# Writing and reading back the parts of keys and queries one part at a time

## The diff under test

The one write becomes three of 128 KB, each issued when its part is made and counted on a semaphore of its own (`kout[i]`, `qout[i]`). The reads of part `i` wait for write `i` alone and are issued part by part. Whoever writes a part again waits for the write of that part in the batch before, and the queries' part 1 gets a semaphore `qp1_s` for its write. Sizes and tables stay as they are.

```diff
--- before.py
+++ after.py
@@ -349,8 +349,8 @@
         mx3, sc3, q3 = count("mx3"), count("sc3"), count("q3")
         mv_s, rstd_s, x1_s, xb_s = (count(n) for n in ("mv_s", "rstd_s", "x1_s", "xb_s"))
         kt_s, kh_s, kr_s, kp1_s, kparts = (count(n) for n in ("kt_s", "kh_s", "kr_s", "kp1_s", "kparts"))
-        qs_s, qr_s, qh_s, qparts = (count(n) for n in ("qs_s", "qr_s", "qh_s", "qparts"))
-        kout, qout = count("kout", 16), count("qout", 16)
+        qs_s, qr_s, qh_s, qp1_s, qparts = (count(n) for n in ("qs_s", "qr_s", "qh_s", "qp1_s", "qparts"))
+        kout, qout = ([count(f"{n}{i}", 16) for i in range(3)] for n in ("kout", "qout"))
         kst_in, qst_in = count("kst_in", (len(PARTS_K) + 1) * 16), count("qst_in", len(PARTS_Q) * 16)
         mhi_s, max_in, pv_s = count("mhi_s"), count("max_in", 2 * 16), count("pv_s", 2)
         mv2_s, rstd2_s, x2_s, xh_s = (count(n) for n in ("mv2_s", "rstd2_s", "x2_s", "xh_s"))
@@ -419,22 +419,26 @@
 
             def put(g, n, parts, made, gone):
 
+
                 if g >= 2:
                     sp.wait_ge(*(kst_in, qst_in)[n].at(g - 2))
-                sp.wait_ge(*made.at(g))
-                sp.dma_start(scr[g % 2, n].rearrange("i (c p) t -> p (i c) t", p=P),
-                             parts[:, :, :, :].rearrange("p i c t -> p (i c) t")).then_inc(gone.sem, 16)
+                for i in range(3):
+                    sp.wait_ge(*made[i].at(g))
+                    sp.dma_start(scr[g % 2, n, i].rearrange("(c p) t -> p c t", p=P), parts[:, i]).then_inc(gone[i].sem, 16)
 
             def kput(g):
-                put(g, 0, kpart, kparts, kout)
+                put(g, 0, kpart, (kh_s, kp1_s, kparts), kout)
 
             def qput(g):
-                put(g, 1, qpart, qparts, qout)
-
-            def stack(g, dst, n, which, arrived):
-                for s, i in enumerate(which):
-                    sp.dma_start(dst[DH * s:DH * (s + 1), :, :],
-                                 scr[g % 2, n, i].rearrange("(d h) t -> d h t", d=DH)).then_inc(arrived.sem, 16)
+                put(g, 1, qpart, (qh_s, qp1_s, qparts), qout)
+
+            def stack(g, dst, n, which, gone, arrived):
+                for i in range(3):
+                    sp.wait_ge(*gone[i].at(g))
+                    for s, part in enumerate(which):
+                        if part == i:
+                            sp.dma_start(dst[DH * s:DH * (s + 1), :, :],
+                                         scr[g % 2, n, i].rearrange("(d h) t -> d h t", d=DH)).then_inc(arrived.sem, 16)
 
             def kget(g):
                 if g >= 2:
@@ -442,19 +446,17 @@
                 if g == 0:
                     sp.wait_ge(mask_out, 16)
                     sp.wait_ge(st_k, 1)
-                sp.wait_ge(*kout.at(g))
                 sp.dma_start(k_st[g % 2][R_MASK:R_MASK + 1, :, :],
                              mscr[g * T:(g + 1) * T].rearrange("(o t) -> o t", o=1)
                              .unsqueeze(1).broadcast_to([1, H, T])).then_inc(kst_in.sem, 16)
-                stack(g, k_st[g % 2], 0, PARTS_K, kst_in)
+                stack(g, k_st[g % 2], 0, PARTS_K, kout, kst_in)
 
             def qget(g):
                 if g >= 2:
                     sp.wait_ge(*ringB.filled(g - 2, "exp3.1"))
                 if g == 0:
                     sp.wait_ge(st_q, 1)
-                sp.wait_ge(*qout.at(g))
-                stack(g, q_st[g % 2], 1, PARTS_Q, qst_in)
+                stack(g, q_st[g % 2], 1, PARTS_Q, qout, qst_in)
 
             def maxrow(g):
                 sp.wait_ge(*ringB.emptied(g, "max"))
@@ -599,7 +601,7 @@
 
             def kparts_(g):
                 if g >= 1:
-                    pool.wait_ge(*kout.at(g - 1))
+                    pool.wait_ge(*kout[2].at(g - 1))
                 pool.wait_ge(*kp1_s.at(g))
                 pool.tensor_tensor(kpart[:, 2], krest[:, :, :], kpart[:, 1], ALU.subtract).then_inc(kparts.sem, 1)
 
@@ -834,8 +836,8 @@
                      "gate0": lambda g: gate(g, 0), "gate1": lambda g: gate(g, 1),
                      "sqT": sqT_,
                      "w:rope": angles, "w:bqk": qk_bias, "kT": keys, "v": values, "q": queries,
-                     "kp": lambda g: first_part(g, kt_s, kt1, kpart, kout, kh_s), "x1T": x1T_,
-                     "qp": lambda g: first_part(g, qr_s, qt1, qpart, qout, qh_s), "max": max_high,
+                     "kp": lambda g: first_part(g, kt_s, kt1, kpart, kout[0], kh_s), "x1T": x1T_,
+                     "qp": lambda g: first_part(g, qr_s, qt1, qpart, qout[0], qh_s), "max": max_high,
                      "pv1": lambda g: weighted(g, 0), "pv3": lambda g: weighted(g, 2), "oT": oT_, "x2T": x2_high,
                      "out": finish}
             for c in range(KT // 2):
@@ -1380,6 +1382,7 @@
             def k_parts(g):
                 if g >= 1:
                     dve.wait_ge(*kparts.at(g - 1))
+                    dve.wait_ge(*kout[1].at(g - 1))
                 dve.wait_ge(*kh_s.at(g))
                 dve.tensor_tensor(krest[:, :, :], kt1[:, :, :], kpart[:, 0], ALU.subtract).then_inc(kr_s.sem, 1)
                 dve.wait_ge(*kr_s.at(g))
@@ -1395,10 +1398,12 @@
 
             def q_parts(g):
                 if g >= 1:
-                    dve.wait_ge(*qout.at(g - 1))
+                    dve.wait_ge(*qout[1].at(g - 1))
+                    dve.wait_ge(*qout[2].at(g - 1))
                 dve.wait_ge(*qh_s.at(g))
                 own.settle(dve.tensor_tensor(qrest[:, :, :], qt1[:, :, :], qpart[:, 0], ALU.subtract))
-                own.settle(dve.tensor_scalar(qpart[:, 1], qrest[:, :, :], 1.0, None, ALU.mult))
+                dve.tensor_scalar(qpart[:, 1], qrest[:, :, :], 1.0, None, ALU.mult).then_inc(qp1_s.sem, 1)
+                dve.wait_ge(*qp1_s.at(g))
                 dve.tensor_tensor(qpart[:, 2], qrest[:, :, :], qpart[:, 1], ALU.subtract).then_inc(qparts.sem, 1)
 
             def score_largest(g, un):
```

## The program it belongs to

```python
x = layernorm(x + attn_ref(x))          # gated recurrence, 4 chunks of 64, and a gated FFN
# cross-attention, queries from x, keys and values from ctx
Q = rope((x @ Wq.T + bq).reshape(b, s, H, D).transpose(0, 2, 1, 3))
K = rope((ctx @ Wk.T + bk).reshape(b, s, H, D).transpose(0, 2, 1, 3))
V = (ctx @ Wv.T + bv).reshape(b, s, H, D).transpose(0, 2, 1, 3)
scores = jnp.einsum('bhqd,bhkd->bhqk', Q, K) / sqrt(D)
scores = jnp.where(mask == 0, neg_inf, scores)
attn = softmax(scores)
x = layernorm(x + jnp.einsum('bhqk,bhkd->bhqd', attn, V).reshape(b, s, E) @ Wo.T + bo)
# three +-1 layers, 512 (x and -x) -> 1024 -> 1024 -> 256
x = layernorm(x + binary_ffn(x))
```

## Baseline

| | before |
|---|---|
| median of 3 runs | 890.84 us (889.0 to 891.39) |
| the profiled execution's own time | 888.45 us |
| its span, first to last instruction | 886.7 us |
| TensorE matmul busy | 800.9 us, 90% |
| TensorE weight loads busy | 626.3 us, 71% |
| VectorE busy | 642.4 us, 72% |
| ScalarE busy | 549.2 us, 62% |
| GpSimd busy | 296.9 us, 33% |
| share of the chain that ended last: PE, DVE, ACT, DMA | 61%, 16%, 9%, 4% |
| granted TensorE clock | 0.998 |
| reads of `scr` into `k_st`, median from issue to landing | 4.5 us, 96 of 128 KB |
| reads of `scr` into `q_st`, the same | 4.3 us, 96 of 128 KB |
| writes of `kpart` and of `qpart` to `scr`, the same | 2.8 us and 2.7 us, 16 each of 384 KB |

### Profiler output for the unedited kernel

One profiled execution on the slowest core, in us unless ns is written; L12 is line 12 of the kernel. 1 busy time (PEld: TensorE's weight loads), 2 busy tenths in 40 slices (PEclk: granted clock), 3 DMA queues, 4 the chain that ended last, 5 costly groups with the idle time before them and its releaser, 6 DMA issues.

```text
span 886.7 us, 17907 instructions
## 1 busy us (share of the span) xinstructions
PE 800.9 (90%) x6856; PEld 626.3 (71%) x6890; DVE 642.4 (72%) x1224; ACT 549.2 (62%) x917; POOL 296.9 (33%) x476
## 2 busy tenths in 40 slices
PE   1687899999999999999999999999999999998986
PEld 1444477877877787877878777877777787876665
DVE  6658486886959596886959595977869595966442
ACT  4644857657494847667584848567584948573432
POOL 7753314152333324151433324151423334141001
PEclk9999999999999999999999999999999999999999
DMA  9033332415042332316042433415061423223000
GB/s 298 13 66 66 67 67 51 71 31 115 14 105 41 79 66 56 78 32 114 14 109 36 80 66 56 84 42 98 14 125 21 89 44 63 59 50 72 1 13 25
DMA packets 52517, 57.47 MB, mean 65 GB/s; under 512 B 7856, under 2 KB 48848, under 8 KB 49360
## 3 DMA queue, kind: packets, MB, share of 16 engines
q1 hardware_dynamic: 52432, 56.31, 30.0%
HBM read 39.24 MB, written 16.79 MB: 63 GB/s over the span
## 4 chain that ended last, share of the span: by engine, by line
PE 61%; DVE 16%; ACT 9%; DMA 4%; issue 4%; POOL 3%; SPq 1%; DVEq 0%; ACTq 0%; POOLq 0%
PE bankC L1118 18%; PE bankA L1053 6%; PE bankC L1102 6%; PE bankA L987 6%; PE slotB L1021 6%; PE slotB L1040 5%; PE bankA L922 5%; DMA q_st<-m_lo 4%; DVE u L1304 2%; ACT pr L794 2%; PE bankA L903 2%; DVE bn L1359 2%; ACT sqT L682 2%; ACT L794 2%; POOL rstd L574 2%
## 5 line engine op out<-in xcount | busy, mean ns | idle before, releaser
L1118 PE MATMUL bankC<-h0h,w 128*128 128x256 f16 x1024 | 233.7, 273 | 0.6 <-DVE h0l L1452 0.5
L1118 PE MATMUL bankC<-h0l,w 128*128 128x256 f16 x1024 | 233.3, 272 | 0.0
L1408 DVE TENSOR_REDUCE nmax<-slotB 128x4 f32<-128x1024 f32 x128 | 150.7, 1216 | 1.8 <-PE slotB L1021 0.3
L794 ACT ACTIVATE pr<-slotB 128x1024 f32<-128x1024 f32 x128 | 127.5, 1028 | 13.3 <-PE slotB L1040 13.0
L1118 PEld LDWEIGHTS bankC<-h0h,w 128*128 128x128 f16 x1024 | 99.9, 98 | 15.2 <-issue 1.2
L1118 PEld LDWEIGHTS bankC<-h0l,w 128*128 128x128 f16 x1024 | 100.1, 98 | 14.2
L1040 PE MATMUL slotB<-q_st,k_st 99*128 99x256 bf16 x512 | 74.7, 274 | 13.4 <-DMA q_st<-m_lo 11.2
L573 POOL TENSOR_SCALAR rstd<-mv 128x2 f32<-128x2 f32 x48 | 9.3, 193 | 215.6 <-DVE mv L1362 214.5
L1021 PE MATMUL slotB<-k_st,q_st 97*128 97x256 bf16 x512 | 76.7, 272 | 4.2 <-DVE nmax L1408 2.5
L1040 PEld LDWEIGHTS slotB<-q_st,k_st 99*128 99x128 bf16 x512 | 43.9, 97 | 38.3 <-DMA q_st<-m_lo 15.9
L1102 PE MATMUL bankC<-xh,w 128*128 128x256 f16 x256 | 57.8, 273 | 14.3 <-DVE xl L1446 13.7
(11 more groups left out here) (206 smaller groups left out, 1752.0 us busy)
## 6 DMA issues: line engine op xcount, KB each, us to landing
k_st<-scr SPq DMA_DIRECT2D x96, 128.0 KB, 4.5
q_st<-scr SPq DMA_DIRECT2D x96, 128.0 KB, 4.3
scr<-kpart SPq DMA_DIRECT2D x16, 384.0 KB, 2.8
scr<-qpart SPq DMA_DIRECT2D x16, 384.0 KB, 2.7
x<-in_x SPq DMA_DIRECT2D x16, 256.0 KB, 3.7
cT<-in_ctxT SPq DMA_DIRECT2D x16, 256.0 KB, 2.7
out<-x SPq DMA_DIRECT2D x16, 256.0 KB, 2.2
pr<-in_k SPq DMA_DIRECT2D x1, 1024.0 KB, 9.6
```

The lines of the kernel that those rows point to most:

```text
L794: act.activation(pr[i % 2][:, c, :, :].rearrange("p h s -> p (h s)"), slotB[ringB.slot(g, name)][:, :], ACT.Exp, scale=DH ** -0.5).then_in ...
L1118: ins = pe.matmul(bankC[ringC.slot(g, name)][:, e * T:(e + 1) * T], w_1[:, i // 2, (2 * m + e) * P:(2 * m + e + 1) * P], (h0h, h0l)[i % 2] ...
L1408: dve.tensor_reduce(nmax[:, hg * HG * NT + n:(hg + 1) * HG * NT:NT], slotB[ringB.slot(g, name)][:, :].rearrange("p (h s) -> p h s", s=S), ...
```

## A guess before measuring

The prediction took TensorE, busy for 90% of the span at the full clock, to bound the kernel. Its terms, -0.5 + 0.5, summed to no change: 890.6 us, between 888.0 and 893.0.

## Measured

About level: a run takes 0.26% less time than it did.

| | before | after |
|---|---|---|
| median of 20 runs each | 891.24 us (889.0 to 894.2) | 888.67 us (887.01 to 892.25) |
| ratio after to before, 95% interval | | 0.9974 (0.9963 to 0.9985) |
| profiled execution's own time | 888.45 us | 890.78 us |
| its span | 886.7 us | 889.0 us |
| its granted TensorE clock | 0.998 | 0.994 |

The change makes the kernel faster by 0.26%, about 2.3 us of 891 (the interval is 1.3 to 3.3 us). The two profiled executions stand the other way round: the one of before is among the fastest of its kernel, the one of after among the slower of its own, so their spans are not to be compared, only what happens at one place.

A forecast was written before the change was run, and what follows sets the result against it.

The forecast's parts named there:

- the change acts only where TensorE waits for the stacked copies: At the first score product: earlier copies shorten the kernel only where TensorE waits for them, at most 1.5 us.
- the reads start earlier: Queries' reads in a middle batch: first near 411 us instead of 413.86, copies landing some 2 to 3 us sooner.
- the gain was put at 0.5 us: First score product's unnamed wait: earlier copies worth 0 to 1.5 us in all, entered in the sum as -0.5.
- a loss of 0.5 us: Row of maxima, with the keys' first write following it: 0 to 2 us in all, +0.5 in the sum.
- the way in which the change was to end slower: Row of maxima: 128 KB write delays its last packets 0.3 us in 15 batches, 4.5 us, 895.5 us; slower 0.15.

## Afterwards

### Why the prediction was right, and where it was off

**Main cause.** The change gains 0.26% (888.67 against 891.24 us, ratio 0.9974, 0.9963 to 0.9985) because SyncE no longer stands for 2.4 us in every batch until the one write of the queries' parts has landed: the reads that make the stacked copy of the queries start 2.4 us earlier and land 2 to 2.5 us earlier. Before, the last of them landed 0 to 0.8 us ahead of the first score product in the middle batches, and in some batches TensorE waited for it: 1.5 us in the trace of before and 2.2 us (1.8 without a named cause, 0.4 put down to the reads) in a kernel in which only the keys were split. It is 0 in the two traces in which the queries were split and nothing was held back. That this edge is real, and that the queries' half of the change is what moves the kernel away from it, shows with a delay of 1.2 to 1.4 us, one waited-for transfer of 512 bytes ahead of the queries' reads: it took the kernel before to 901.33 us. With the queries' parts split the delayed kernel ran at 889.46 us, with the keys' parts split at 902.50 us, and with both at 890.62 us. Without the delay the halves differ too little to be told apart in time: 889.94 us with the queries' parts split (ratio 0.9970 to 1.0004), 890.92 with the keys' (0.9981 to 1.0006).

**Right: the change acts only where TensorE waits for the stacked copies.** The trace of before had 1.5 us of unnamed idle time ahead of the first score product, and it is gone. The measured 2.3 us (1.3 to 3.3) agrees with the waits that the traces show, 1.5 to 2.2 us. The prediction called the 1.5 us the most that could be gained; that is the number of one execution, and the same wait was 2.2 us in another kernel that still wrote the queries' parts in one piece.

**Right in the main: the reads start earlier, by 2.4 us where about 3 were forecast.** In the batch that the prediction read, the first read was to come about 3.5 us after the first part's start, and it comes after 3.24, where it was 6.37. But that batch was a late one: in most the reads had come after 5.6 us, so that the change moves them by 2.4. The first read still follows the making of the last part, 2.8 us after the first part's start as before. What is gone is the wait for a landing: SyncE's waits for the queries' write were 36.2 us in 15 batches, and are 0.4 us in one. The last of the three smaller writes was issued at 411.9 us and took 1.8 to land. Had the reads waited for it, they would have started at 413.7 us instead of 412.35, so by this estimate 1.0 us of the 2.4 comes from the last write being smaller and 1.4 from not waiting for it. A write of 128 KB lands after 1.8 us, where 384 KB took 2.7. The Trainium skill, in "DMA: Bandwidth & Descriptors", section "Anatomy of one DMA — SWDGE (gpsimd) path", fits a transfer as about 2.0 us plus its bytes at 436 GB/s, which gives an estimate of 2.3 and 2.9 us. That fit is for transfers issued by GpSimd; these are SyncE's, and the traces' 1.8 and 2.7 us decide.

**Off: the gain was put at 0.5 us inside a possible 0 to 1.5.** The term was read as an upper bound and then cut to a third, on the ground that the copies would land in time in which TensorE works anyway. That holds for most batches, and not for the second and the last, where the 0.62 and 0.83 us lay. The prediction took the reads to run until 416.50 us and the scores to start at 421.70, which looks like 5 us to spare; but 416.50 is the end of their issue, and the last of them landed at 421.6. A wait that the trace shows ending at the instruction that needs the copy should have been counted whole. Nor was the variation between executions thought of: with a margin of some 0.4 to 0.5 us (of the 1.2 us of delay put into each batch of the kernel before, TensorE waited for 0.77) a slightly later read is a wait in that batch.

**Off: a loss of 0.5 us, and of 4.5 us in the way in which the change was to end slower, for the keys' first write right behind the row of maxima.** It costs nothing that can be seen. TensorE's wait for the row was 12.6 us in the trace of after, against 11.2 us in before, and this looks like that loss, but it does not hold over the eight traces of this study: in the four with the keys' parts split the wait was 12.6, 11.1, 11.8 and 10.6 us, mean 11.5, and in the four with the keys in one piece 11.2, 11.9, 11.9 and 11.0 us, mean 11.5 again. It varies by itself: one middle batch of after had 1.6 us where most have 0.6, and with only the queries' parts split, so with the keys' in one piece, one had 1.9.

**The clock is not the cause.** The profiled execution of after had a lower granted clock, 0.994 against 0.998. Over the timed executions the mean is 0.9939 for after (20 executions) and 0.9943 for before (29, timed beside the later kernels): no difference that would make after faster.

**The sum.** Predicted were 890.6 us and no change (within 0.3%) as the likeliest outcome, with a range of 888.0 to 893.0. Measured were 888.67 us and 0.26% less, inside the range and short of the 0.3%, though clear of noise. (Its terms of -0.5 and +0.5 leave the 890.84 us of before and not 890.6, and 4.5 us more are 895.3 and not 895.5; neither matters here.) Right about where the change acts, the prediction weighed a certain small gain and an unproven small loss as equals.

### What to carry to other kernels

Look at how much time lies between a copy's landing (the last read's issue plus its time to landing) and its first use, batch by batch, and not only whether a wait has its name: in this kernel the waits had none, and fell in the second and the last batch. Look as well at what the issuing engine waits for: here 36.2 us of SyncE's waits for one write named the path that the change shortens. When a change is worth less than the runs can divide, put the same small delay on the disputed path of every version: 1.2 to 1.4 us of delay made 10 to 13 us of difference between kernels that had lain within 3 us of each other. One high number in a single trace (12.6 us for the row of maxima) is compared with other traces before it becomes a cost.

### What the runs showed that was not expected

**A waited-for transfer of 512 bytes cost SyncE 1.2 us in the middle batches, not the 1.9 us** that the row of maxima takes from issue to landing. The kernel before has 2.80 us from the queries' write to their first read in most batches, and 4.00 us with that transfer put ahead of the reads.

**TensorE's granted clock fell in the start of some executions.** The windows of the kernel after (stretch, its length, TensorE's busy time and count, granted clock, share of the DMA engines, GB/s):

```profile
53.30:75.00 21.70, 16.21 (x80) 1.00 0.66 109
75.00:80.00 5.00, 4.85 (x21) 0.66 0.01 3
80.00:95.00 15.00, 12.10 (x77) 1.00 0.09 27
95.00:100.00 5.00, 4.18 (x28) 0.68 0.31 84
100.00:106.00 6.00, 5.41 (x52) 0.98 1.03 128
```

In 5 us the mean is 0.66, which mixes full speed and half (2.4 and 1.2 GHz). TensorE had been busy for 16.21 of the 21.70 us ahead of it. The trace of before has 1.00 in all five stretches. A fall between 75 and 85 us is in four traces (after, the queries' half alone, after with the delay, the keys' half with the delay) and not in the other four, two of which have the queries' parts in one piece and no delay, one in one piece with the delay, and one split with the delay. So neither the split of the queries' parts nor the delay decides it alone; three of the four traces with that split have it and one of the other four, and eight traces are too few to tell this from chance. It would work against the change, not for it. By the end of the first batch after was 0.34 us behind: its last row of maxima was issued at 90.45 us, that of before at 90.11. The fall near 95 us, where the profiled execution of after lost another 1.1 us against that of before by the next row of maxima (141.26 against 139.84 us), is in five of the eight traces. With one long wait for the row of maxima, at 541 us and 1.0 us more than in its neighbours, these make 2.4 us, and later batches bring the lag to 3.1 us (787.41 against 784.32); the last batch, where the wait of 0.83 us is gone, gives 0.7 back. The span ends 2.3 us the longer. What makes it come in one execution and not in another is left open.
